# Four-layer GNN kernel: transposed h5 from the second layer, contiguous stationary operands and new lags in the scores stage

### What does this kernel compute?

```python
h = relu(layernorm(x))                      # "h5" in the kernel
qg = (h @ Wq)[src].reshape(-1, H, HD)
kg = ((h @ Wk)[dst] * SCALE + edges @ Wek * SCALE).reshape(-1, H, HD)
scores = einsum('ehd,ehd->eh', qg, kg) @ Wexp
a = softmax over the edges of one source (segment_max, exp, segment_sum)
v_e = ((h @ Wv)[dst] + edges @ Wev).reshape(-1, HE, HD)
agg = segment_sum(a[:, :, None] * v_e, src)
self_c = segment_sum(v_e * (src == dst), src)
x = x + (self_c - agg) @ Wout + bout
```

### What was edited?

The second layer writes two more tensors: h5 transposed (one more set of TensorE transposes, a ScalarE copy and a store), and the transposed attributes with the columns of each tile made contiguous (a ScalarE copy and a store). The scores stage loads both. It no longer transposes h5; ScalarE makes a tile-ordered copy of the spread rows; v and the scores use contiguous stationary operands; q is written to bank 2 instead of sharing bank 0 with the transposes; the scores are written into bank 4 (v's) instead of bank 3 (k's); the gathered rows have four slots instead of two; and the lags and orders of all engines' lists change.

```diff
 # second_layer
+                            sp.wait_ge(attr_tiled, g + 1)
+                            sp.dma_start(attr_tiled_rows[bass.ds(g * P, P), :], attr_by_tile[:, s, :]
+                                         ).then_inc(tiled_stored[s], 16)
+                        def store_turned(g, k, s, first):
+                            sp.wait_ge(h_copied, g + 1)
+                            sp.dma_start(h5_turned_rows[bass.ds(g * P, P), :], h5_t[:, s, :]
...
-                        ring_loop(sp, NG, 2, [(1, load), (3, load_x), (3, store_attr), (5, store)])
+                        ring_loop(sp, NG, 2, [(1, load), (3, load_x), (3, store_attr), (5, store), (7, store_turned)])
+                        def tile_attr(g, k, s, first):
...
+                            act.activation(attr_by_tile[:, s, :].rearrange("d (j p) -> d j p", j=J),
+                                           attr_t[:, s, :].rearrange("d (p j) -> d j p", j=J), ACT.Copy
+                        def copy_own(g, k, s, first):
...
+                            act.activation(h5_t[:, s, :], psum[4][:, :], ACT.Copy).then_inc(h_copied, 1)
-                                               (0, index)])
+                                               (0, index), (6, copy_own), (2, tile_attr)])
+                        def turn_h(g, k, s, first):
...
+                            turn_tiles(pe, psum[4], h5[:, s], True).then_inc(h_turned, 1)
-                        ring_loop(pe, NG, 2, [(4, multiply), (3, pre), (2, turn), (2, count)])
+                        ring_loop(pe, NG, 2, [(4, multiply), (3, pre), (2, turn), (2, count), (6, turn_h)])
 # scores
-                xs = tile("xs", [P, 2, J, D])
+                xs = tile("xs", [P, 4, J, D])
+                score_bank = psum[4][:, 0:J * HEADS]
-                            sp.dma_start(flat(ho[:, s]), block_rows(h5_own, g)).then_inc(h_landed[s], 16)
+                            sp.dma_start(ho_t[:, s, :], h5_turned_rows[bass.ds(g * P, P), :]).then_inc(h_landed[s], 16)
+                            sp.dma_start(attr_tiled[:, s, :], attr_tiled_rows[bass.ds(g * P, P), :]
-                                wait_on_pool(pool, src_normed, g - 1)
-                                wait_on_pool(pool, x_copied, g - 1)
+                                wait_on_pool(pool, src_normed, g - 3)
+                                wait_on_pool(pool, x_copied, g - 3)
-                        ring_loop(pool, NG, 4, [(1, half(fetch)), (5, put)])
+                        ring_loop(pool, NG, 4, [(1, fetch), (6, put)])
-                            spread_ends(dve, hd_t[:, s, :], mask[:, s, :], psum[2], e, g).then_inc(spread, 1)
+                            spread_ends(dve, hd_t[:, s, :], mask[:, s, :], ho_t[:, s, :], e, g).then_inc(spread, 1)
-                            dve.tensor_tensor(qk[:, s, :], psum[0][:, :], keys[:, s, :], ALU.mult).then_inc(qk_done, 1)
+                            dve.tensor_tensor(by_tile(qk[:, s, :]), tiled(psum[2][:, :]), tiled(keys[:, s, :]), ALU.mult
+                                              ).then_inc(qk_done, 1)
-                        ring_loop(dve, NG, 4, [(4, half(multiply)), (2, half(measure)), (4, score), (2, half(factors)),
-                                               (2, half(encode)), (3, half(pick)), (2, half(spread_own))])
+                        ring_loop(dve, NG, 4, [(3, half(factors)), (5, half(multiply)), (3, half(spread_own)), (2, measure),
+                                               (1, half(encode)), (5, score), (2, half(pick))])
+                        def copy_tiled(g, k, s, first):
...
+                            act.activation(by_tile(hd_tiled[:, s, :]), tiled(hd_t[:, s, :]), ACT.Copy
-                        ring_loop(act, NG, 4, [(2, half(root)), (3, half(copy_turned)), (2, normalise), (3, half(copy_keys)),
-                                               (3, copy_values), (2, half(table)), (2, half(take)), (3, ready),
-                                               (0, half(index))])
+                        ring_loop(act, NG, 4, [(2, half(table)), (4, ready), (0, index), (4, half(copy_tiled)), (3, normalise),
+                                               (2, half(take)), (4, half(copy_turned)), (4, half(copy_keys)), (4, copy_x),
+                                               (2, half(root)), (4, copy_values)])
-                                pe.wait_ge(qk_done, g)
+                                pe.wait_ge(src_copied, g)
                             turn_tiles(pe, psum[0], hs[:, s], True).then_inc(src_turned, 1)
-                                pe.matmul(o, in_order(hd_t[:, s, :], j), w_kv[:, D:2 * D], start=True, stop=False)
-                                last = pe.matmul(o, in_order(attr_t[:, s, :], j), w_ekv[:, D:2 * D], start=False,
+                                pe.matmul(o, hd_tiled[:, s, j * P:(j + 1) * P], w_kv[:, D:2 * D], start=True, stop=False)
+                                last = pe.matmul(o, attr_tiled[:, s, j * P:(j + 1) * P], w_ekv[:, D:2 * D], start=False,
-                            pe.matmul(psum[0][:, :], weights["L3_gnn_Wq"][:, :], hs_t[:, s, :], start=True, stop=True
+                            if not (first and g == 0):
+                                pe.wait_ge(qk_done, g)
+                            pe.matmul(psum[2][:, :], weights["L3_gnn_Wq"][:, :], hs_t[:, s, :], start=True, stop=True
+                            pe.wait_ge(v_ready, g + 1)
-                                last = pe.matmul(psum[3][:, j * HEADS:(j + 1) * HEADS], in_order(qk[:, s, :], j),
+                                last = pe.matmul(score_bank[:, j * HEADS:(j + 1) * HEADS], qk[:, s, j * P:(j + 1) * P],
-                        ring_loop(pe, NG, 4, [(3, half(turn)), (4, half(score)), (2, half(turn_own)), (3, half(project_k)),
-                                              (3, half(project_q)), (3, half(project_v)), (3, half(pick_rows)),
-                                              (2, half(turn_hi)), (2, half(count))])
+                        ring_loop(pe, NG, 4, [(2, half(turn_hi)), (4, half(turn)), (4, half(project_k)), (2, half(count)),
+                                              (5, half(score)), (4, half(project_q)), (2, half(pick_rows)),
+                                              (4, half(project_v))])
```

More of the change, by code:

```diff
@@ L119, in gnn_kernel @@
         attr_turned_rows = dram("attr_turned_rows", (NG * P, ROWS))
+        attr_tiled_rows = dram("attr_tiled_rows", (NG * P, ROWS))
+        h5_turned_rows = dram("h5_turned_rows", (NG * P, ROWS))
         x2_bare = dram("x2_bare", (NODES, D))
@@ L1742, in second_layer @@
             attr_stored = sem2("l2_attr_stored")
+            attr_tiled = sem("l2_attr_tiled")
+            tiled_stored = sem2("l2_tiled_stored")
+            h_turned = sem("l2_h_turned")
+            h_copied = sem("l2_h_copied")
+            h_turned_stored = sem2("l2_h_turned_stored")
             written = sem2("l2_written")
@@ L1771, in second_layer @@
                 h5 = tile("h5", [P, 2, J, D])
+                h5_t = tile("h5_t", [P, 2, ROWS])
+                attr_by_tile = tile("attr_by_tile", [P, 2, ROWS])
                 ot = tile("ot", [P, 2, J, D])
@@ L1816, in store_attr @@
                                          ).then_inc(attr_stored[s], 16)
-                        ring_loop(sp, NG, 2, [(1, load), (3, load_x), (3, store_attr), (5, store)])
+                            sp.wait_ge(attr_tiled, g + 1)
[4 more added lines that the diff above has]
+                            sp.dma_start(h5_turned_rows[bass.ds(g * P, P), :], h5_t[:, s, :]
+                                         ).then_inc(h_turned_stored[s], 16)
+                        ring_loop(sp, NG, 2, [(1, load), (3, load_x), (3, store_attr), (5, store), (7, store_turned)])
                         all_landed(sp, attr_stored, NG)
+                        all_landed(sp, tiled_stored, NG)
+                        all_landed(sp, h_turned_stored, NG)
                         all_landed(sp, x_stored, NG)
@@ L1936, in copy_turned @@
                             act.activation(attr_t[:, s, :], psum[1][:, :], ACT.Copy).then_inc(attr_copied, 1)
+                        def tile_attr(g, k, s, first):
+                            act.wait_ge(attr_copied, g + 1)
+                            if not first:
+                                act.wait_ge(tiled_stored[s], 16 * k)
+                            act.activation(attr_by_tile[:, s, :].rearrange("d (j p) -> d j p", j=J),
+                                           attr_t[:, s, :].rearrange("d (p j) -> d j p", j=J), ACT.Copy
+                                           ).then_inc(attr_tiled, 1)
+                        def copy_own(g, k, s, first):
+                            act.wait_ge(h_turned, g + 1)
+                            if not first:
+                                act.wait_ge(h_turned_stored[s], 16 * k)
+                            act.activation(h5_t[:, s, :], psum[4][:, :], ACT.Copy).then_inc(h_copied, 1)
```

(73 more changed lines are left out.)

### What did one profiled run look like?

How to read it: one execution, slowest core, us unless ns; L and a number is a source line. 1 busy time by engine, 2 the same in 40 slices (tenths; PEclk the granted TensorE clock), 3 DMA queues, 4 the chain that set the end, 5 groups by cost and what they waited for, 6 DMA issues and landing times. The chain is left out here.

```text
span 4320.6 us, 61468 instructions
## 1 busy us (share of the span) xinstructions
PE 2888.9 (67%) x13260; PEld 2213.3 (51%) x13260; DVE 2806.5 (65%) x6864; ACT 1757.6 (41%) x4225; POOL 2502.8 (58%) x2374
## 2 busy tenths in 40 slices
PE   4666136666667777677777578777588888882454
PEld 1333036656567767455555355555465555551343
DVE  7877145655669999577877678888444444444554
ACT  0544035555546665477777423333233333330000
POOL 0555155555558887577777467777344444441577
PEclk9889567777778888788888788888788988995555
DMA  1788976556569999577677556666222222222454
GB/s 34 200 213 218 75 110 182 170 168 180 169 214 345 344 346 350 167 259 244 240 250 250 196 184 228 215 224 215 97 88 89 83 87 89 83 88 32 138 166 129
DMA packets 698512, 773.20 MB, mean 179 GB/s; under 512 B 236729, under 2 KB 431727, under 8 KB 698429
## 3 DMA queue, kind: packets, MB, share of 16 engines
q1 hardware_dynamic: 604124, 621.77, 48.5%
q0 software_dynamic: 69056, 150.30, 11.4%
q10 hardware_dynamic: 25248, 0.20, 0.6%
HBM read 428.08 MB, written 369.60 MB: 185 GB/s over the span
## 5 line engine op out<-in xcount | busy, mean ns | idle before, releaser
L234 POOL DMA_INDIRECT l_hs<-h_table,l_idx x392 | 402.3, 1026 | 282.9 <-PE bank L226 112.9
L234 POOL DMA_INDIRECT sc_xs<-x_table,sc_idx x196 | 188.5, 962 | 390.3 <-issue 360.2
L444 DVE CUSTOM_DVE_ANT_0 sc_picked<-bank,sc_onehot_lo 128x392 f32<-128x392 f32 x196 | 109.6, 567 | 367.7 <-PE bank L472 362.8
L234 POOL DMA_INDIRECT c_xs<-x_table,c_idx_a x196 | 184.9, 943 | 279.4 <-issue 114.3
L2496 POOL DMA_INDIRECT out<-l_o,l_row x196 | 216.8, 1106 | 163.6 <-DVE l_o L2539 104.9
L1024 PE MATMUL bank<-w_L_gnn_W1l,c_sums 128*128 128x128 f32 x392 | 134.4, 444 | 243.2 <-issue 189.2
L582 POOL DMA_INDIRECT sorted_edges<-sort_edge_in,sort_place_u x196 | 192.6, 982 | 177.7 <-DMA sort_edge_in<-edge_rows 107.9
L234 POOL DMA_INDIRECT c_ys<-y_table,c_idx x196 | 203.9, 1040 | 99.7 <-issue 48.1
L1836 POOL DMA_INDIRECT out<-l_ot,l_out_idx x196 | 219.0, 1117 | 66.8 <-issue 57.0
L2105 POOL DMA_INDIRECT by_source<-sc_line,sc_place_u x196 | 192.0, 980 | 87.5 <-issue 58.8
L1024 PEld LDWEIGHTS bank<-w_L_gnn_W1l,c_sums 128*128 128x128 f32 x392 | 110.0, 329 | 253.8 <-issue 253.3
(11 more groups left out here) (343 smaller groups left out, 9726.2 us busy)
## 6 DMA issues: line engine op xcount, KB each, us to landing
c_xn<-x SPq DMA_DIRECT2D x196, 256.0 KB, 6.3
x_table<-l_x SPq DMA_DIRECT2D x147, 256.0 KB, 4.3
x_table<-x SPq DMA_DIRECT2D x49, 512.0 KB
y_table<-c_yn SPq DMA_DIRECT2D x98, 256.0 KB, 5.2
c_yn<-y_table SPq DMA_DIRECT2D x98, 256.0 KB
h_table<-c_hn SPq DMA_DIRECT2D x98, 256.0 KB, 6.8
x_bare<-c_xhn SPq DMA_DIRECT2D x98, 256.0 KB, 6.8
l_xn<-x_bare SPq DMA_DIRECT2D x98, 256.0 KB, 2.8
```

The costliest lines, as they stand in the source:

```text
L234: pool.indirect_dma_start(into[:, s, j, :], None, table_ap, bass.IndirectOffsetOnAxis(ap=idx[:, s, j:j + 1], axis=0)).then_inc(done, 16)
L444: dve.tensor_tensor_reduce(t["picked"][:, a % 2, :], row_banks[a % n][:, 0:LO], t["onehot_lo"][:, s, a, :], 1.0, 0.0, ALU.mult, ALU.add, t ...
```

### How long did it take before?

| | |
|---|---|
| median of 3 runs | 4325.56 us (4323.44 to 4328.37) |
| the profiled execution, its time and span | 4322.26 us, 4320.6 us |
| TensorE matmul (PE) busy | 2888.9 us, 67% |
| VectorE (DVE) busy | 2806.5 us, 65% |
| GpSimd (POOL) busy | 2502.8 us, 58% |
| ScalarE (ACT) busy | 1757.6 us, 41% |
| DMA moved | 773.20 MB, mean 179 GB/s |
| second layer in the span | about 2500 to 3060 us; PE busy 237.8 and POOL 230.2 of 300 us from 2700 |
| scores stage in the span | about 3063 to 3927 us; PE busy 557.4, DVE 279.3, ACT 208.6, POOL 294.4 of 650 us from 3200; granted clock 0.90, DMA share 0.28 |

### What happened to the run time?

Faster: a run takes 6.9% less time than it did.

The changed kernel takes 4023.26 us (median of four runs, 4018.0 to 4028.35) against 4324.5 us: a ratio of 0.9307, interval 0.9286 to 0.9327, 301 us less. The forecast of 4085 us, 4030 to 4155, had the direction and lies too high. The profiled execution has a span of 4016.3 us.

What follows compares the result with a forecast made beforehand. The prediction took a ring through ScalarE, about 11.9 us per group, to bound the scores stage. Sum: 4325 - 255 (ring) + 10 (ramp) + 5 (second layer) = 4085 us, range 4030 to 4155.

Steps and rivals of the forecast that it cites:

- The passes of v and the scores: Scores stage, TensorE: contiguous stationary operands cut v from 3.6 to 2.0 us and the scores from 1.9 to 1.0 per group.
- The clock: Scores stage, TensorE: granted clock 0.90 recovers without the gap, giving 1.7 us per group back on the k products.
- What would hold the new period: Scores stage: a ring from v through ScalarE's copies and normalising, q, table rows to v sets about 11.9 us per group.
- GpSimd's eight indirect DMAs: Scores stage: at about 0.96 + 0.3 us each they need 10.1 us per group and do not set the period.
- TensorE itself: Scores stage: 10.3 us of TensorE work is left per group, not expected to set the period.
- GpSimd's 315.4 us of idle time before the gathers: Scores stage before the change: the gathers wait 315.4 us, most of it for buffers.
- that ring's length: Scores stage: about 11.9 us per group with semaphores, 5.2 us less than before, times 49 is 255 us.
- the ramp: Scores stage: a deeper ramp of the loop takes back some 10 us of the gain.
- the semaphores' share: Scores stage, ring through ScalarE: some 0.8 us per group for semaphores between engines, included in the 11.9 us.
- The new tile-ordered copy: Scores stage, ScalarE: one of the copies after v in the ring, put at 0.6 us per group.
- The second layer: Second layer: added turn, copies and stores may stretch GpSimd's full 11.3 us per group; 5 us put on it.

### Why the prediction had the direction right and the size wrong

**Main cause of the 301 us.** The scores stage is a loop of 49 groups, and its mean period fell from 17.09 to 10.51 us, because TensorE no longer waits for a late VectorE product with its clock lowered by the wait, and because it loads contiguous instead of strided stationary operands. About three fifths of the gain come from the order of the work and two fifths from the operands, as each alone shows. In the old kernel VectorE took a group's product of q and k only after the lookups, and TensorE stood 2.2 us before the next transposes, which go into the bank that holds q. With only that product moved ahead of the lookups the old kernel took 0.9569 of its time (3.76 us less per group); with only contiguous stationary operands it took 0.9726 (2.48 us less). Together that is 6.24 of the 6.58 us. The rest is not taken apart: the transposes of the destinations' rows left TensorE (0.71 us), a wait of 0.94 us for ScalarE came in, and with the gap gone the operands save their 2.65 us in full. The stage lost 309 us, the second layer gave back 7.

**The passes of v and the scores** were forecast to fall to 2.0 and 1.0 us per group with contiguous operands and measure 1.78 and 0.96, so this step held. With strided operands put back in the changed kernel it took 4113 us, so 90 us hang on the stride. A load of 128 columns 4 apart took 327 ns, of contiguous ones 192 ns, both with the granted clock at 0.99 or more. The Trainium skill, "SBUF — State Buffer", section "Door 1: The DMA port swizzle", describes SBUF in 16-byte lines and a penalty for each access that crosses to a new one; 4 float32 apart is one line per element, and the measured loads agree in direction.

**The clock** was forecast to recover once TensorE's gap closed, worth 1.7 us on the two k products of a group. It did, for 1.55: with the product moved and nothing else, the granted clock of the stretch rose from 0.90 to 0.99 and the two products fell from 3.27 to 1.79 us, and in the changed kernel the clock is 1.00 and they take 1.72. A pass of the first one took 1126 ns before and takes 594 now, about the factor between the two levels, 1.2 and 2.4 GHz. A wait of 2.2 us thus cost 3.76. With the contiguous operands alone, gap kept, the clock even fell to 0.85. The Trainium skill, "TensorE: Matmul & The Clock Gate", section "What's actually happening", names just these two levels for an engine that idled and one that was busy; the trace agrees.

**What would hold the new period** was forecast to be a ring, a chain of work that comes back to its own start in the next group: v on TensorE, ScalarE's copies and normalising, q, the table rows, v again. That was right in kind. A gather less per group changed nothing (10.51 us), normalising moved out of the ring brought 10.22 us and took away TensorE's wait of 0.94 us, and v's longer passes put back into the ring came back in full (1.84 us).

The forecast set GpSimd's eight indirect DMAs at 10.1 us, well below the ring's 11.9. The margin was far thinner. With normalising moved out, GpSimd issued 263 of them in 350 us without a pause, 10.65 us for eight, and the period stayed at 10.66 us in the middle of the stage. TensorE itself was put at 10.3 us and needs 9.79, which is the group's 10.73 without the wait of 0.94. The forecast also took most of GpSimd's 315.4 us of idle time before the gathers for a wait for buffers. The row names no releaser for it ("issue" for 314.5); the code has a wait for the normalised rows at that place, and with four slots instead of two the idle time shrank to the issue gaps, so the reading is likely and not shown by the row.

**The step that failed is that ring's length, 11.9 us forecast and 10.73 measured in the steady part of the stage**, 1.17 x 49 = 57 us of the miss of 62. The rest is mainly the ramp, the filling and draining of the loop: put at 10 us, it cost 2, as 49 periods of 6.35 us less (17.08 to 10.73) make 311 us and the stage lost 309; the last two groups take only 6.74 and 5.69 us. The forecast summed the durations of ScalarE's instructions and added some 0.8 us for semaphores between the engines. Here is ScalarE's timeline after, from the copy of v to the copy that q waits for:

```profile
3503.30 0.60 ACT L2271 ACTIVATE sc_line<-bank 128x512 f32<-128x512 f32 x1 [4.85 <-PE bank L2317]
3503.80 0.49 ACT L484 ACTIVATE sc_table<-bank 128x392 f32<-128x392 f32 x1
3504.17 0.21 ACT L2284 ACTIVATE sc_place_u<-sc_place 128x4 uint32<-128x4 f32 x1
3504.27 0.20 ACT L2229 ACTIVATE sc_idx<-src_row_of 128x4 uint32 x1
3504.36 1.14 ACT L2258 ACTIVATE sc_hd_tiled<-sc_hd_t 128x512 f32<-128x512 f32 x1
3505.39 1.64 ACT L766 ACTIVATE sc_hs<-sc_xs,sc_shift,sc_scale 128x128 f32<-128x128 f32 x4
3506.92 0.59 ACT L490 ACTIVATE sc_hi_turned<-bank 128x512 f32<-128x512 f16 x1
3507.40 0.60 ACT L2252 ACTIVATE sc_hs_t<-bank 128x512 f32<-128x512 f32 x1
```

Each instruction starts about 0.1 us before the one ahead of it ends: 0.60 us long, the next begins after 0.50; 0.49 long, after 0.37; 0.21, after 0.10. The first seven durations sum to 4.87 us and take 4.10. Inside this list the semaphores cost nothing extra: ScalarE stands idle only before the first line. From the copy of v (3503.30) q's start is 4.75 us away, q to the rows 0.96, the rows 3.04, v and its hand-over to ScalarE 1.99: 10.74 us. The forecast had 4.95 for ScalarE's part, 3.2 for the rows and 2.0 for v. So those sizes were 0.4 us too long in all, and nearly all of the semaphores' share does not exist; the hand-overs from v to ScalarE (0.2 us) and from ScalarE to q (0.05 us) are all that the timelines show, and they are in these figures. The Trainium skill, "Perfetto Trace Analysis", section "Optimizing Scalar/DVE Operations", says that an instruction's profiled latency partly overlaps the next one; the timeline agrees, at 0.1 us per instruction.

**A term missed the other way.** The new tile-ordered copy was put at 0.6 us and takes 1.14 us, in the ring, so ScalarE's part came out only 0.2 us shorter than forecast and not 0.7. It cost the kernel little: with 1.6 us of normalising taken out of the same ring the time fell only 13 us, as the gathers then held the middle of the stage.

**The second layer** was forecast to lose 5 us and its rows of output took 6.8 us longer. The indirect DMAs there, which had no idle but issue gaps, went from 1121 and 1046 to 1143 and 1064 ns from 2600 to 3000 us, beside 0.78 instead of 0.68 of DMA share. Small, as forecast; which of the added stores, copies or transposes did it was not separated.

**The bank for q**, which the forecast did not price, is worth nothing: with q written back into the bank of the transposes the ratio was 0.9305 against 0.9307.

### What carries over to other kernels?

Before moving operands or banks, look for the one instruction that the bound engine waits for at the start of its loop and ask whether its inputs were ready a step earlier: here one moved VectorE instruction gave 4.3% of the time, and 1.5 of the 3.8 us gained per group came from the clock. When the length of a ring is summed from a profile, take starts to starts on the same engine, not durations, and add semaphore time only where the engine really stood waiting. Compare it with a period from the middle of the stage: the mean over all groups, 10.51 us, lies below the steady 10.73. An engine with no idle time is not yet the limit: take a piece of its work away and see whether the period moves.

### What did the runs show of the hardware that was not expected?

- Reading columns 4 apart costs ScalarE and VectorE too: the 128x512 tile-ordered copy took 1137 ns on ScalarE (other copies of that size about 600), and the q.k product 1096 ns on VectorE with two strided reads, against 666 before. No run changed the stride of these reads alone.
- GpSimd's indirect scatter takes 1105 ns on average after the change, 982 before; the first of the four is often the long one (1.36 and 1.58 us in two neighbouring groups, 0.96 for the later ones). With one gather less the scatters stayed at 1130 ns. They did not set the changed kernel's period; their cause was not tried.
- With contiguous operands alone and the gap unchanged, the granted clock went from 0.90 to 0.85, although TensorE had less to do.
- In the middle of the stage the changed kernel repeats to 0.02 us (10.71 to 10.75), while with normalising moved the groups spread from 9.62 to 14.5 us at nearly the same mean; the spread comes with VectorE's waits for gathered rows of up to 4.7 us.
